# Two batches in one window: expert tiles of one beside attention and routing of the next, in a fused four-block kernel

## The chip, the cores and the metric

One core of a Trainium2 chip runs the whole kernel; the metric is device microseconds of one execution. The engines are TensorE (PE), VectorE (DVE), ScalarE (ACT), GpSimd (POOL) and SyncE (SP), each with an instruction stream of its own in program order; they meet at semaphores, and transfers run on queues that an engine issues them to.

## The reference

Eight batches of 512 tokens of 256 numbers, and a context of 1024 positions for each, go through four gated residual blocks, `x = x + tanh(g) * block(layernorm(x))`, all in fp32:

```python
x = x + tanh(g_xattn[0]) * _L0_xattn_ref(_layernorm(x), ctx_1024, ...)   # 16 heads, rotary keys, clipped softmax
x = x + tanh(g_ffn[0])   * _L0_ffn_ref(_layernorm(x), ...)               # product keys, 8 experts of 4096 a head
x = x + tanh(g_xattn[1]) * _L1_xattn_ref(_layernorm(x), ctx, ctx, mask, ...)
x = x + tanh(g_ffn[1])   * _L1_ffn_ref(_layernorm(x), ...)               # router, top 2 of 8 experts, shared expert
```

The second block, for each token and each of 4 heads, takes the best 8 of 4096 experts, fetches their hidden rows and weighs them:

```python
hg = H_all[eidx]
act = _gelu(jnp.einsum('nhkf,nf->nhk', hg, x_proj)) * probs
acc = jnp.einsum('nhk,nhkf->nf', act, hg)
```

The third block is attention without a softmax: `logits = relu(q k^T) / sqrt(dk) + mask`, `out = relu(logits v)`, with q, k and v through a relu as well. The fourth sends each token, times a sigmoid gate, to two of eight experts of width 512, `out = (silu(x w_in) * (x w_sw)) w_out`, and to a shared expert of the same form.

## The kernel before

A first stage (`rope_attention`) does the rotary attention of all batches, a second (`key_queries`) the queries, the projections and the table of 4096 x 128 hidden rows in DRAM. The third, `keys_and_layer1`, does the other three blocks and is all that the change touches.

*Keys.* A batch has 16 units, each of a tile of 128 tokens and a head. For a unit POOL issues 8 gathers (L1313), one row of 128 numbers per token each, into one of three row slots, `ROW_SLOT`. DVE multiplies the rows with the projection and sums (`dot`, L1640, L1644), ACT applies gelu (L1414), and DVE weighs the rows and adds them up (`weigh`, L1652 to L1663), which counts `used` and gives the slot to the next unit. PE transposes and projects the sums of a tile (`accT`, `keys`), DVE adds them to x (`add_keys`). Before that PE scores a batch against the subkeys (`s`), and DVE picks the best lists and experts (`lists`, `choose`).

*Attention and routing.* `RowNorm` takes statistics and normalises on DVE; POOL does the power between (`power`, L701, L704). PE makes transposes, queries, keys, values, and for 8 tiles of 128 context positions `score` (L2034) and `value` (L1951); DVE adds the mask (L1800), which SP loads. DVE chooses two experts of eight and computes places (`route_choice`, `route_places`); POOL scatters the gated rows to expert slots in DRAM (`scatter`, L1330).

*Experts.* The shared expert has `FT` = 4 steps (L1962, L1951). Then come `TILES` = 15 tiles of 128 rows: SP loads one from DRAM, PE transposes it (L1989), makes two products (L1977), ACT silu (L1474), DVE the product of both (L1762), PE transposes this (L1998) and multiplies with the output weights (L2008), with ACT copies between (L1478, L1492, L1499), and SP stores the result. PE reads the tiles' expert numbers into registers first. POOL gathers the results back by token (`results_back`, L1342) and DVE adds them (`add_results`, L1750, L1753).

*Order.* Each engine's code has a `batch(b)` that walks attention, routing, shared expert and tiles of one batch in turn. The key work of the next batches is hung on points of this walk by tables written by hand, such as:

```python
DOT_AT = {"normed": [(1, 1)], ("kt", 4): [(1, 2)], ("kt", 7): [(1, 3)], "normed2": [(1, 4)], "routed": [(1, 5)],
```

On POOL the order of a batch is power, unit 2, results of the batch before, units 3 to 5, power, units 6 and 7, scatter, units 8 to 15, and units 0 and 1 of the batch after. Tiles have double buffers for `xs`, `xsT`, `hid`, hidden transposes and `y`, several of which share memory with attention's tensors (`ctxT`, mask, logits, `qp`).

## Time and profile before

| | |
|---|---|
| median of the runs | 4211.53 us (4209.15 to 4214.47, 3 runs) |
| the profiled execution | 4212.31 us, span of the profile 4210.7 us |
| rotary attention | 0 to 1978 us |
| queries, projections, table | 1978 to 2068 us |
| keys of the first batch | 2068 to 2302 us |
| a batch of the rest | 2302 to 2543, 2543 to 2785, and so on to 4003 us |
| last batch | 4003 to 4211 us |

The trace is of one execution. PE is TensorE's matmuls, PEld its weight loads; register, branch, semaphore and DMA-issuing instructions are not counted as busy. "Idle before" is the time for which an engine stood still ahead of an instruction, with what released it; "issue" there means that the profile shows nothing that it waited for. PEclk is the granted TensorE clock as a share of full speed.

### The profile page before, as it was taken

How to read it: one execution, taken by the hardware profiler on the slowest of the kernel's cores; microseconds unless marked ns; L12 is line 12 of the kernel's file. 1: busy time of each engine (PE TensorE's matmuls, PEld its weight loads, DVE VectorE, ACT ScalarE, POOL GpSimd, SP SyncE). 2: the span in 40 equal slices, each digit the busy share in tenths (PEclk: the TensorE clock that was granted, in tenths of full speed). 3: DMA queues.
4: the chain of work that ended last, by engine and by line, in shares of the span. 5: the costliest groups of instructions: out<-in, count | busy, mean ns of one | idle time of the engine just before them, and what ended most of it. 6: DMA issues, size and time to landing. Idle time of an engine off the chain costs nothing. (4 is left out here: it accounts for less than half of the span.)

```text
span 4210.7 us, 41712 instructions
## 1 busy us (share of the span) xinstructions
PE 3518.8 (84%) x11808; PEld 1627.7 (39%) x11808; DVE 2593.5 (62%) x4568; ACT 1462.9 (35%) x2139; POOL 2417.1 (57%) x1758
## 2 busy tenths in 40 slices
PE   7999999999999999997632887787788778778877
PEld 2232332323233232323311554444444444445544
DVE  3857758485866858565575666665666666566521
ACT  3433434343434434342310242333424232342412
POOL 5647566574757556463267657565665766567410
PEclk9999999999999999998855998988989898898989
DMA  2011010101001010002386435353332534234311
GB/s 96 21 31 25 16 41 15 41 21 31 20 16 41 15 41 21 20 21 74 111 167 88 82 64 98 71 99 60 77 88 63 96 71 101 56 71 96 63 52 47
DMA packets 140463, 245.11 MB, mean 58 GB/s; under 512 B 32208, under 2 KB 88720, under 8 KB 137872
## 3 DMA queue, kind: packets, MB, share of 16 engines
q0 software_dynamic: 41216, 96.54, 15.2%
q1 hardware_dynamic: 98880, 145.78, 11.5%
q8 instruction: 116, 1.90, 0.2%
q14 instruction: 107, 0.88, 0.1%
q10 hardware_dynamic: 144, 0.00, 0.0%
HBM read 165.79 MB, written 42.86 MB: 50 GB/s over the span
## 5 line engine op out<-in xcount | busy, mean ns | idle before, releaser
L1313 POOL DMA_INDIRECT s_rows<-hidden_table,s_expert_at x1024 | 1076.1, 1051 | 678.5 <-issue 661.1
L496 DVE TENSOR_SCALAR s_probs<-ps_scores 128x1024 f32<-128x1024 f32 x512 | 616.2, 1212 | 428.4 <-PE ps_scores L615 378.8
L375 ACT ACTIVATE s_probs<-s_probs 128x1024 f32<-128x1024 f32 x512 | 541.4, 1057 | 881.9 <-DVE s_probs L496 880.1
L615 PE MATMUL ps_scores<-s_query,s_krope 64*128 64x512 f32 x2048 | 589.7, 654 | 46.5 <-DVE s_probs L496 36.7
L629 PE MATMUL ps_av<-s_probs,s_v 128*64 128x512 f32 x2048 | 554.9, 623 | 1.8 <-DVE s_oT L485 1.0
L280 POOL TENSOR_TENSOR s_pool_prob_sum<-s_pool_prob_sum,s_probs 128x1024 f32<-128x1024 f32 x192 | 453.3, 2361 | 66.3 <-ACT s_probs L375 51.4
L1762 DVE TENSOR_TENSOR s_logits<-s_logits,s_ps_b 128x512 f32<-128x512 f32 x152 | 104.5, 687 | 487.5 <-PE s_ps_b L1977 292.6
L259 POOL TENSOR_TENSOR s_krope<-s_kraw,s_cosT 128x1024 f32<-128x1024 f32 x64 | 150.5, 2351 | 411.4 <-ACT s_kraw L354 411.4
L615 PEld LDWEIGHTS ps_scores<-s_query,s_krope 64*128 64x128 f32 x2048 | 158.0, 188 | 469.3 <-issue 289.5
L1977 PE MATMUL s_ps_a<-s_w_in,s_ctxT_or_tiles 128*128 x480 | 256.1, 661 | 42.7 <-issue 31.9
L478 DVE RECIPROCAL s_recip<-s_recip 128x128 f32<-128x128 f32 x256 | 238.4, 939 | 62.6 <-ACT s_recip L352 62.6
L2008 PE MATMUL s_ps_o<-s_w_out,s_ctxT_or_tiles 128*128 x960 | 235.3, 388 | 44.2 <-PE s_ps_o L1998 43.6
L629 PEld LDWEIGHTS ps_av<-s_probs,s_v 128*64 128x64 f32 x2048 | 108.5, 136 | 368.8 <-issue 294.3
L564 PE MATMUL ps_misc<-s_wkv,s_ctxT 128*128 128x512 f32 x512 | 241.0, 608 | 0.7 <-ACT s_v L347 0.7
L574 PE MATMUL ps_misc<-s_ctxT,s_wkv 128*128 128x512 f32 x512 | 239.5, 611 | 1.9 <-ACT s_latT L343 1.0
L1977 PE MATMUL s_ps_b<-s_w_sw,s_ctxT_or_tiles 128*128 x480 | 228.8, 599 | 0.0
L263 POOL TENSOR_TENSOR s_kswap<-s_kswap,s_sinT 128x1024 f32<-128x1024 f32 x64 | 150.7, 2355 | 133.8 <-DMA s_kswap<-s_kraw 133.8
L469 DVE TENSOR_TENSOR s_prob_sum<-s_prob_sum,s_probs 128x1024 f32<-128x1024 f32 x128 | 224.0, 1750 | 0.0
L276 POOL TENSOR_TENSOR s_pool_prob_sum<-s_probs 128x1024 f32<-128x1024 f32 x64 | 153.3, 2395 | 122.8 <-DVE s_prob_sum L469 113.0
L2008 PEld LDWEIGHTS s_ps_o<-s_w_out,s_ctxT_or_tiles 128*128 128x128 f32 x960 | 172.5, 189 | 86.5 <-issue 67.9
L266 POOL TENSOR_TENSOR s_krope<-s_krope,s_kswap 128x1024 f32<-128x1024 f32 x64 | 180.7, 2824 | 5.0
L1903 PE MATMUL s_ps_m<-ident,s_acc 128*128 128x128 f32 x256 | 45.7, 335 | 164.4 <-DVE s_acc L1663 164.4
(204 smaller groups left out, 5307.1 us busy)
## 6 DMA issues: line engine op xcount, KB each, us to landing
s_kswap<-s_kraw SPq DMA_DIRECT2D x256, 128.0 KB, 2.3
s_rows<-hidden_table,s_expert_at POOLq DMA_INDIRECT x1024, 3.6
s_mask_or_rows<-in_maskT SPq DMA_DIRECT2D x64, 256.0 KB, 3.6
s_mask_or_rows<-expert_slots SPq DMA_DIRECT2D x120, 128.0 KB, 2.4
expert_results<-s_mask_or_rows SPq DMA_DIRECT2D x120, 128.0 KB, 2.1
s_context<-in_ctx POOLq DMA_DIRECT2D x8, 1024.0 KB, 5.4
s_ctxT_or_tiles<-in_ctxT SPq DMA_DIRECT2D x8, 1024.0 KB, 9.5
s_x_in<-in_x POOLq DMA_DIRECT2D x8, 512.0 KB, 4.6
```

Source lines behind the costliest of these rows:

```text
L280: nc.gpsimd.tensor_tensor(pool_sum[:], pool_sum[:], p, ALU.add).then_inc(pool_added, 1)
L375: nc.scalar.activation(p, p, ACT.Exp, scale=SCALE).then_inc(exp_done, 1)
L469: nc.vector.tensor_tensor(psum[:], pool_sum[:] if first else psum[:], probs[:, i % PROB_SLOTS, :], ALU.add).then_inc(added, 1)
L478: ins = nc.vector.reciprocal(recip[:, c], recip[:, c])
L496: nc.vector.tensor_scalar(probs[:, i % PROB_SLOTS, :], ps_s[i % SCORE_SLOTS][:], CLIP / SCALE, -CLIP / SCALE, ALU.min, ALU.max).then_inc(c ...
L564: ins = nc.tensor.matmul(out[:], ctxT[:, c, kt * P:(kt + 1) * P], wkv[:, c, INNER + h * HALF:INNER + (h + 1) * HALF], start=c == 0, stop=c ...
L574: ins = nc.tensor.matmul(out[:], wkv[:, c, t * P:(t + 1) * P], ctxT[:, c, h * HALF:(h + 1) * HALF], start=c == 0, stop=c == DC - 1)
L615: ins = nc.tensor.matmul(ps_s[i % SCORE_SLOTS][:, a * SEQ:(a + 1) * SEQ], krope[head, t % K_SLOTS, kt * P:(kt + 1) * P], query[head, t % 2 ...
L629: ins = nc.tensor.matmul(ps_av[t % 2][DHEAD * a:DHEAD * (a + 1), :], v[:, kt, col:col + DHEAD], probs[:, i % PROB_SLOTS, a * SEQ:(a + 1) * ...
L1313: nc.gpsimd.indirect_dma_start(out=rows[:, slot, k, :], out_offset=None, in_=d["table"], in_offset=bass.IndirectOffsetOnAxis(ap=expert_at[ ...
L1977: ins = nc.tensor.matmul(out[:], xsT[:, i % 2, c, :], w[:, bass.ds(e, 1), c, :].rearrange("p a f -> p (a f)"), start=c == 0, stop=c == DC - 1)
L2008: ins = nc.tensor.matmul(ps_y, hT[:, i % 2, f, :], w_out[:, bass.ds(e, 1), f, :].rearrange("p a n -> p (a n)"), start=f == 0, stop=f == FT ...
```

## The change

There are `BATCH` + 2 = 10 windows. In window b an engine does attention and routing of batch b, shared expert and tiles of batch b-1, brings back the results of b-2, and does the key work of b+1 and b+2. Five tables give each engine's order in a window: a step's value is a sort key, and the second field of its name is its batch, relative to b. Shared expert and tiles get buffers of their own (`xs`, `xsT`, `y`, `hid`, `hidT`, one each of `xsT`, `hid` and `hidT`), and one PSUM bank each for the two products, the hidden transposes and the outs; scores move to the two banks of the small jobs. The product is written over its first factor, the mask is loaded into the logits' slot and the logits are added in place, attention's relu is done in PSUM. x has three buffers, the context is loaded in two halves, the expert slots and results in DRAM exist twice (twice as many clearing transfers). A unit's dot becomes eight `tensor_tensor_reduce` of 128x128, each of which multiplies and sums. PE's step of a tile is now: transposes of the last hidden tile, products, rows of the next tile, outs of the last. Gathers are listed in halves of four. The gathers of units 0 and 1 of batch 1, a dot and the first statistics move from the prologue into window 0.

```diff
...
+PE_AT = {
+    ("shared", -1, 0): 0, ("shared", -1, 1): 3.5, ("sums", -1, 0): 7, ("shared", -1, 2): 8.7, ("accT", 0, 3): 12.2,
+    ("sums", -1, 1): 13.1, ("keys", 0, 3): 14.8, ("shared", -1, 3): 15.2, ("sums", -1, 2): 18.7, ("rows", -1): 20.4,
+    ("sums", -1, 3): 20.6, ("tile", -1, 0): 22.4, ("xT", 0, 0, 0): 26, ("xT", 0, 0, 1): 27, ("tile", -1, 1): 28,
+    ("q", 0, 0): 32.4, ("q", 0, 1): 34, ("score", 0, 0): 36, ("tile", -1, 2): 37.7, ("score", 0, 1): 43.5,
+    ("value", 0, 0): 45.2, ("score", 0, 2): 47, ("value", 0, 1): 48.7, ("tile", -1, 3): 50.4, ("score", 0, 3): 56.3,
...
+    ("tile", -1, 13): 156, ("s", 2, 3, 1): 162, ("tile", -1, 14): 163, ("tile", -1, 15): 169}
+DVE_AT = {
+    ("dot", 0, 15): 3.5, ("mult", -1, 0): 5.2, ("weigh", 0, 15): 7.5, ("mult", -1, 1): 11, ("mult", -1, 2): 14.6,
+    ("dot", 1, 0): 15, ("addk", 0, 3): 16, ("stats", 0, 0): 16.5, ("weigh", 1, 0): 19, ("mult", -1, 3): 20.5,
+    ("normed", 0, 0): 21.5, ("shared_in", -1): 24, ("results", -2): 25, ("mult", -1, 4): 26.6,
...
+    ("logits", 0, 3): 58.2, ("weigh", 1, 3): 60, ("logits", 0, 4): 61.8, ("dot", 1, 4): 66, ("mult", -1, 8): 67.4,
+    ("weigh", 1, 4): 70.5, ("logits", 0, 5): 72, ("addk", 1, 0): 74.5, ("lists", 2, 0, 0): 75.2, ("logits", 0, 6): 76.6,
+    ("dot", 1, 5): 77, ("weigh", 1, 5): 80.5, ("mult", -1, 9): 82.4, ("lists", 2, 0, 1): 85.2, ("logits", 0, 7): 87,
+    ("dot", 1, 6): 87.5, ("weigh", 1, 6): 91, ("update", 0): 92, ("stats", 0, 1): 93, ("addv", 1, 0): 95.8,
+    ("addv", 1, 1): 97, ("dot", 1, 7): 98, ("lists", 2, 1, 0): 99, ("normed", 0, 1): 100.5, ("weigh", 1, 7): 101.5,
...
+    ("weigh", 1, 13): 173, ("dot", 1, 14): 178.5, ("weigh", 1, 14): 182}
+ACT_AT = {
+    ("silu", -1, 0): 2, ("gelu", 0, 15): 5, ("silu", -1, 1): 5.5, ("silu", -1, 2): 10.7, ("accT", 0, 3): 13.1,
...
+    ("q", 0, 0): 34, ("out", -1, 0): 34.5, ("q", 0, 1): 35.7, ("exp", 1, 1): 36.5, ("gelu", 1, 1): 38,
+    ("hidden", -1, 1): 38.5, ("silu", -1, 6): 40, ("rows", -1, 3): 42, ("out", -1, 1): 44, ("queries", 2, 0): 45,
...
+    ("out", -1, 14): 171.5, ("gelu", 1, 14): 180.2}
+POOL_AT = {
+    ("gather", 1, 0, 0): 0, ("gather", 1, 0, 1): 5, ("back", -2, 0): 10, ("back", -2, 1): 15, ("power", 0, 0): 20,
+    ("gather", 1, 1, 0): 21.5, ("gather", 1, 1, 1): 26.5, ("gather", 1, 2, 0): 31.6, ("gather", 1, 2, 1): 36.6,
+    ("gather", 1, 3, 0): 41.7, ("gather", 1, 3, 1): 46.7, ("gather", 1, 4, 0): 51.8, ("gather", 1, 4, 1): 56.8,
+    ("gather", 1, 5, 0): 62, ("gather", 1, 5, 1): 67, ("gather", 1, 6, 0): 72, ("gather", 1, 6, 1): 77,
+    ("gather", 1, 7, 0): 82, ("gather", 1, 7, 1): 87, ("gather", 1, 8, 0): 92, ("power", 0, 1): 97,
+    ("gather", 1, 8, 1): 98.5, ("gather", 1, 9, 0): 103.5, ("gather", 1, 9, 1): 108.5, ("gather", 1, 10, 0): 113.6,
+    ("gather", 1, 10, 1): 118.6, ("gather", 1, 11, 0): 123.7, ("gather", 1, 11, 1): 128.7, ("scatter", 0, 0): 134,
+    ("scatter", 0, 1): 139, ("gather", 1, 12, 0): 144, ("gather", 1, 12, 1): 149, ("gather", 1, 13, 0): 154,
+    ("gather", 1, 13, 1): 159, ("gather", 1, 14, 0): 164, ("gather", 1, 14, 1): 169, ("gather", 1, 15, 0): 174,
+    ("gather", 1, 15, 1): 179}
+SP_AT = {
+    ("in", -1, 0): 0, ("in", -1, 1): 0.5, ("proj", 1, 1): 11, ("query", 2, 0): 21, ("query", 2, 1): 21.5,
+    ("in", -1, 2): 21.8, ("in", -1, 3): 26.5, ("stored", -2): 28, ("mask", 0, 0): 28.2, ("mask", 0, 1): 28.4,
...
+KEY_WORK = ("dot", "gelu", "weigh", "accT", "keys", "addk", "proj")
+
+
+def window(at, b):
 
 
     out = []
-    if lists and point in SCORES_AT:
-        out.append(("s",) + SCORES_AT[point])
-    if keys and point in ACC_AT:
-        out.append(("accT", ACC_AT[point]))
-    if keys and point in KEYS_AT:
-        out.append(("keys", KEYS_AT[point]))
+    for name in sorted(at, key=at.get):
+        kind, batch = name[0], b + name[1]
+        if 0 <= batch < BATCH and not (batch == 0 and kind in KEY_WORK):
+            out.append((kind, batch) + name[2:])
     return out
...
+JOB = {name: n for n, name in enumerate(JOBS)}
...
-        x_next, x_now = sb("x_next", [P, XT, DIM]), sb("x_now", [P, XT, DIM])
+        x_three = [sb(f"x{n}", [P, XT, DIM]) for n in range(3)]
...
-        pick = prod[:].rearrange("p (n a) -> p n a", a=TOP)
+        found = sb("found", [P, TOP * D_HIDDEN])
+        prod = found[:].rearrange("p (k f) -> p k f", k=TOP)
...
-        shared_a = sb("ctxT_or_tiles", [P, DC * CTX])
-        ctxT = shared_a[:].rearrange("p (c s) -> p c s", c=DC)
-        xsT = shared_a[:, 0:2 * DC * P].rearrange("p (n c s) -> p n c s", n=2, c=DC)
-        hT = shared_a[:, 2 * DC * P:2 * DC * P + 2 * FF].rearrange("p (n f s) -> p n f s", n=2, f=FT)
-        yg = shared_a[:].rearrange("p (k j n) -> p k j n", k=2, j=XT)
-        shared_b = sb("qp_or_gated", [P, DC * SEQ])
+        xT, ctxT = sb("xT", [P, DC, SEQ]), sb("ctxT", [P, DC, CTX // 2])
...
+        shared_b = sb("qp_or_rows", [P, DC * SEQ])
         qp = shared_b[:].rearrange("p (c s) -> p c s", c=DC)
         gated_rows = shared_b[:].rearrange("p (j n) -> p j n", j=XT)
-        shared_c = sb("mask_or_rows", [P, 2 * SEQ])
-        mask = shared_c[:].rearrange("p (n s) -> p n s", n=2)
-        xs = shared_c[:, 0:2 * DIM].rearrange("p (n s) -> p n s", n=2)
-        y = shared_c[:, 2 * DIM:4 * DIM].rearrange("p (n s) -> p n s", n=2)
-        logits = sb("logits", [P, LOGIT_SLOTS, SEQ])
-        act_in, hid = logits[:, 2, :], logits[:, 0:2, :]
...
         ps_o = ctx.enter_context(nc.psum_tensor("s3_ps_o", [P, XT, DIM], F32))
-        ps_a = [ctx.enter_context(nc.psum_tensor(f"s3_ps_a{c}", [P, HALF], F32)) for c in range(2)]
-        ps_b = [ctx.enter_context(nc.psum_tensor(f"s3_ps_b{c}", [P, HALF], F32)) for c in range(2)]
-        ps_h = ps_o[:, 0:2, :].rearrange("p a (f s) -> p (a f) s", f=2)
-        ps_y, ps_xs = ps_o[:, 2, :], ps_a[1][:, 0:DIM]
+        ps_a = ctx.enter_context(nc.psum_tensor("s3_ps_a", [P, HALF], F32))
+        ps_b = ctx.enter_context(nc.psum_tensor("s3_ps_b", [P, HALF], F32))
+        ps_h = ctx.enter_context(nc.psum_tensor("s3_ps_h", [P, HALF], F32))
+        ps_y = ctx.enter_context(nc.psum_tensor("s3_ps_y", [P, HALF], F32))
...
+            def gather(kb, u, ks, first=False):
 
...
+                for k in ks:
                     at = u * TOP + k
                     nc.gpsimd.indirect_dma_start(
                         out=rows[:, slot, k, :], out_offset=None, in_=d["table"],
                         in_offset=bass.IndirectOffsetOnAxis(ap=expert_at[:, at:at + 1], axis=0),
                     ).then_inc(gathered[slot], 16)
 
-            def scatter(b):
-
...
+                for name in window(ACT_AT, b):
+                    kind, m, *n = name
+                    if kind == "silu":
+                        i = n[0]
+                        act.wait_ge(a_ready, STEPS * m + i + 1)
+                        to = hidT if i < FT and i % 2 else hid
+                        nc.scalar.activation(to[:], ps_a[:], ACT.Silu).then_inc(a_out, 1)
+                    elif kind == "rows":
+                        act.wait_ge(xsT_made, TILES * m + n[0] + 1)
+                        nc.scalar.copy(xsT[:].rearrange("p c s -> p (c s)"), ps_a[:, 0:DIM]).then_inc(xsT_out, 1)
+                    elif kind == "hidden":
+                        act.wait_ge(hT_made, TILES * m + n[0] + 1)
+                        nc.scalar.copy(hidT[:], ps_h[:]).then_inc(hT_out, 1)
...
             def dot(kb, u):
 
-                slot, done = ROW_SLOT[u], (UNITS2 * kb + u) * WEIGH
+                slot = ROW_SLOT[u]
                 mine = slot_units(slot)
-                dve.wait_ge(gathered[slot], 16 * TOP * (len(mine) * kb + mine.index(u) + 1))
                 if u % KEY_HEADS == 0:
                     j = u // KEY_HEADS
-                    dve.wait_ge(proj_loaded[j % 2], 16 * (2 * kb + j // 2 + 1))
-                nc.vector.tensor_tensor(prod[:].rearrange("p (k f) -> p k f", f=D_HIDDEN), rows[:, slot],
-                                        proj[:, u // KEY_HEADS % 2, :].unsqueeze(1).to_broadcast([P, TOP, D_HIDDEN]),
-                                        ALU.mult).then_inc(weighed, 1)
-                dve.wait_ge(weighed, done + 1)
-                nc.vector.tensor_reduce(dots[:, u % 2, :], prod[:].rearrange("p (k f) -> p k f", f=D_HIDDEN), AX.X,
-                                        ALU.add).then_inc(dotted, 1)
-
-            def weigh(o, b, kb, u):
+                    stop_until(dve, proj_loaded[j % 2], 16 * (2 * kb + j // 2 + 1))
+                dve.wait_ge(gathered[slot], 16 * TOP * (len(mine) * kb + mine.index(u) + 1))
+                for k in range(TOP):
+                    ins = nc.vector.tensor_tensor_reduce(
+                        prod[:, k, :], rows[:, slot, k, :], proj[:, u // KEY_HEADS % 2, :],
+                        1.0, 0.0, ALU.mult, ALU.add, dots[:, u % 2, k:k + 1])
+                ins.then_inc(dotted, 1)
...
+                    elif kind == "mult":
+                        i = n[0]
+                        h = hidT if i < FT and i % 2 else hid
+                        stop_until(dve, a_out, STEPS * m + i + 1)
+                        dve.wait_ge(b_ready, STEPS * m + i + 1)
+                        nc.vector.tensor_tensor(h[:], h[:], (ps_h if i < FT and i % 2 else ps_b)[:],
+                                                ALU.mult).then_inc(h_ready, 1)
+                    elif kind == "logits":
+                        kt = n[0]
+                        name, slot = ("score", m, kt), logits[:, kt % KEY_SLOTS, :]
+                        stop_until(dve, mask_in[kt % KEY_SLOTS],
+                                   16 * (MASKS[kt % KEY_SLOTS] * m + kt // KEY_SLOTS + 1))
+                        wait_made(dve, name)
+                        nc.vector.scalar_tensor_tensor(slot, ps_m[bank(name)][:], 0.0, slot, ALU.max,
+                                                       ALU.add).then_inc(misc_out[bank(name)], 1)
...
+            def tile_hidden(m, i):
+                pe.wait_ge(h_ready, m * STEPS + FT + i + 1)
+                if i:
+                    pe.wait_ge(hT_out, TILES * m + i)
+                for f in range(FT):
+                    ins = nc.tensor.transpose(ps_h[:, f * P:(f + 1) * P], hid[:, f * P:(f + 1) * P], ident[:])
+                ins.then_inc(hT_made, 1)
+
+            def tile_products(m, i, e):
+                pe.wait_ge(xsT_out, TILES * m + i + 1)
+                pe.wait_ge(h_ready, m * STEPS + FT + i)
+                for w, out, done in ((w_in, ps_a, a_ready), (w_sw, ps_b, b_ready)):
                     for c in range(DC):
-                        ins = nc.tensor.matmul(out[:], xsT[:, i % 2, c, :],
+                        ins = nc.tensor.matmul(out[:], xsT[:, c, :],
                                                w[:, bass.ds(e, 1), c, :].rearrange("p a f -> p (a f)"),
                                                start=c == 0, stop=c == DC - 1)
                     ins.then_inc(done, 1)
 
-            def tile_rows(b, i):
-
...
+                    elif kind == "tile":
+                        i = n[0]
+                        if i == 0:
+                            expert = tile_experts(m)
+                        else:
+                            tile_hidden(m, i - 1)
+                        if i < TILES:
+                            tile_products(m, i, expert[i])
+                        if i + 1 < TILES:
+                            tile_rows(m, i + 1)
+                        if i:
+                            tile_outs(m, i - 1, expert[i - 1])
...
```

## Rows read from the trace of the kernel before

**Rows 1.** The page: busy time and share, and PE's granted clock by slices.

```profile
PE 3518.8 (84%) x11808; PEld 1627.7 (39%) x11808; DVE 2593.5 (62%) x4568; ACT 1462.9 (35%) x2139; POOL 2417.1 (57%) x1758
...
PEclk9999999999999999998855998988989898898989
```

**Rows 2.** Table by stage; columns in its first row, (x) counts instructions.

```profile
core 0: us, PE busy (x) PEld busy (x) DVE busy (x) ACT busy (x) POOL busy (x), PEclk, DMA share, GB/s
...
2543.00:2785.00 242.00, 194.06 (x644) 117.95 (x644) 151.22 (x372) 85.27 (x145) 151.24 (x145) 0.91 0.39 79
4003.00:4211.00 208.00, 160.18 (x540) 97.89 (x540) 35.48 (x80) 42.06 (x82) 24.62 (x27) 0.88 0.15 47
```

**Rows 3.** All gathers of line 1313 from 2302 to 4003.

```profile
L1313 POOL DMA_INDIRECT s_rows<-hidden_table,s_expert_at x880: 942/951/1972, 2301.8 to 3983.5; - x176
...
  issue: 598.5, 880
...
DMA to landing us min/median/max: 3.0/3.5/8.5
```

**Rows 4.** Timeline of POOL: start, duration, and in brackets its idleness before.

```profile
2655.10 0.95 POOL L1313 DMA_INDIRECT s_rows<-hidden_table,s_expert_at  x1 [0.30 <-issue]
...
2671.45 0.95 POOL L1313 DMA_INDIRECT s_rows<-hidden_table,s_expert_at  x1 [14.14 <-issue]
...
2688.33 1.58 POOL L1313 DMA_INDIRECT s_rows<-hidden_table,s_expert_at  x1 [7.12 <-issue]
```

**Rows 5.** POOL's groups of instructions in one batch, 2543 to 2785.

```profile
L1313 POOL DMA_INDIRECT s_rows<-hidden_table,s_expert_at x127 | 133.4, 1051 | 85.9 <-issue 85.9
...
L704 POOL TENSOR_TENSOR s_norm_rstd<-s_norm_rstd,minus_half 128x4 f32<-128x4 f32 x1 | 1.0, 1039 | 0.1
L701 POOL TENSOR_TENSOR s_norm_rstd<-s_norm_meanvar,epsilon 128x4 f32<-128x4 f32 x1 | 0.2, 210 | 0.0
```

**Rows 6.** Chain that ended last, in the last batch: start, duration, what.

```profile
4086.36 3.10 issue
...
4111.75 0.37 issue
4112.12 1.97 PE s_ps_o L2008 x8
4114.09 1.72 PE s_ps_a L1977 x4
...
4118.56 1.97 PE s_ps_o L2008 x8
```

**Rows 7.** Timeline of POOL: the first gather of batch 1.

```profile
2278.79 0.95 POOL L1313 DMA_INDIRECT s_rows<-hidden_table,s_expert_at  x1 [0.30 <-issue]
```

**Rows 8.** DVE's groups of instructions in one batch, 2543 to 2785.

```profile
L1640 DVE TENSOR_TENSOR s_prod<-s_rows,s_proj 128x1024 f32<-128x1024 f32 x16 | 19.6, 1222 | 0.9
L1644 DVE TENSOR_REDUCE s_dots<-s_prod 128x8 f32<-128x1024 f32 x16 | 19.5, 1220 | 0.5
L1762 DVE TENSOR_TENSOR s_logits<-s_logits,s_ps_b 128x512 f32<-128x512 f32 x19 | 13.1, 687 | 53.6 <-PE s_ps_b L1977 29.1 <-ACT s_logits L1474 20.9 <-PEq L2001 3.1
...
L1663 DVE TENSOR_TENSOR s_acc<-s_rows 128x128 f32<-128x128 f32 x15 | 4.4, 292 | 0.7
...
L1807 DVE SCALAR_TENSOR_TENSOR s_x_now<-s_x_now,gate,s_x_next 128x1024 f32<-128x1024 f32 x1 | 1.3, 1279 | 0.0
```

**Rows 9.** ACT's loads of function tables from 2302 to 4003.

```profile
L1414 ACT ACT_TABLE_LOAD x90 | 115.5, 1283 | 1.6
L1474 ACT ACT_TABLE_LOAD x77 | 98.8, 1283 | 1.5
```

**Rows 10.** Chain that ended last: the tail.

```profile
4190.20 0.38 ACT s_mask_or_rows L1499
...
4206.32 1.28 DVE s_x_now L1753
```

**Rows 11.** Timeline of DVE: one unit weighed.

```profile
2556.55 0.16 DVE L1652 TENSOR_TENSOR s_dots<-s_acts,s_prob 128x8 f32<-128x8 f32 x1
...
2559.19 0.29 DVE L1663 TENSOR_TENSOR s_acc<-s_rows 128x128 f32<-128x128 f32 x1
2559.40 0.68 DVE L1800 SCALAR_TENSOR_TENSOR s_logits<-s_ps_a,s_mask_or_rows 128x512 f32<-128x512 f32 x1
```

1030 lines of the change are left out of this document (444 added, 586 removed).

## Prediction

> **What bounds the kernel now.** I read the page first, for which engines could be a bound at all, then a table by stage, because the shares of the whole span mix the rotary attention of the first 1978 us, which the change leaves alone, with the part it rewrites. The page shows PE at 84% and POOL at 57% of the span, and PE's granted clock at nine tenths or more in the first half and mostly eight or nine tenths in the second [rows 1]. The stage table [rows 2] is where the case is decided: a batch of the second part takes 242 us, of which PE is busy 194.06 us at a clock of 0.91, DVE 151.22, ACT 85.27 and POOL 151.24. No engine is full. PE at full clock would need 194.06 x 0.91 = 177 us.
>
> POOL's busy time understates it. Each indirect transfer, one row per token, is 0.95 us when nothing disturbs it, and then 0.30 us pass before the next can start, though nothing holds it [rows 4]; the mean of one is 1.051 us [rows 5], so the pitch is 1.351 us. A batch has 144 of them (128 gathers of L1313, 8 scatters of L1330, 8 of L1342), that is 194.5 us, and two norm steps (L701 with L704, 1.3 us each [rows 5]) make 197.1. The remaining 45 us are waits: before 880 gathers of the steady seven batches POOL was idle 598.5 us in all [rows 3], and taking 0.30 off each leaves 334.5 us, 47.8 a batch. They come in lumps of 7 to 14 us before the first gather of a unit [rows 4], where the code waits for `used`, that is for DVE to have weighed the unit that held this row slot. The list of instructions puts 85.9 us of idleness on L1313 in one batch [rows 5]: 127 x 0.30 = 38 plus 48 of waits. So POOL's row fetch with its waits is as long as the batch; PE has its holes where attention, routing and norms leave it nothing to do.
>
> **The change, part by part.** It merges two batches in one window: attention and routing of batch b run beside shared expert and tiles of b-1, and every engine gets one order of its own, written as sort keys. There are ten windows. Windows 2 to 6 carry everything, 0 and 1 lack the tiles or the results of an earlier batch, 7 has no gathers, 8 only shared expert and tiles of the last batch, 9 only its results.
>
> *POOL.* Same instructions: 144 x 1.351 + 2.6 = 197.1 us a full window, 136 x 1.351 + 2.6 = 186.3 us in windows 0 and 1. The halving of a gather into fours adds no transfer. POOL is idle beyond that only where it waits: at the gathers for `used`, at the norm steps for DVE's statistics, at the scatter for routing, at the results for stores. I walked POOL's order with this pitch against the other tables' keys. Unit 0 ends at 10.7 us, the results at 21.4, the second norm step is reached at 103.5, when the tables have its statistics done at about 102.6; unit 11 ends at 142.6 and the places of the scatter are known at about 140; the last gather ends at 196. Each wait is just met. From 125 to 146 DVE's list holds some 45 us of work (two dots, two weighs, four products of 0.687 [rows 8], the places, three pieces of choice, a list) against 36 us between its keys, but POOL's pitch stretches the plan there by 8 us. I take 5.5 us of waits per full window (bounds 0 and 48, the present figure [rows 3]); it is nearer zero because each unit's weigh stands right after its dot in DVE's order, no longer at a point of the tile loop. Windows 0 and 1 get 4 and 9 us, since window 0 starts with the last row's weigh and first statistics still to come. So the full window is 202.6, window 0 190.3, window 1 195.3.
>
> *PE.* Work stays: 177 us at full clock, plus 3.1 us in which it loads the expert numbers into registers [rows 6], now once a window and in the middle of it. Between 180 and 194 (its clock as now), under 202.6, with its work spread over the window instead of holes between phases. The products, transposes and outs of a tile are reordered so that the transposes of the hidden tile precede the next products; the 0.37 us that PE now waits after them each tile [rows 6] goes. A tile was 4118.56 - 4112.12 = 6.44 us, and falls to 6.07, or to 5.82 if the 0.25 us goes too by which its outs group (1.97) exceeds a products group of as many columns (1.72 [rows 6]); I take 5.84. The single buffers for `xsT` and `hid` are covered by PE's other steps: a copy or a product (0.687 us [rows 8]) lies beside products of 3.4 us. If that cover fails, PE waits 0.7 to 1.3 us per tile, 10 to 20 us a window, which PE's slack of 10 to 20 just holds.
>
> *DVE.* The dot was a multiply of 1.222 and a reduction of 1.220 us [rows 8], 2.5 us with gaps. It becomes eight multiply-and-sum instructions of 128x128, an operation that this trace does not show. Nearest: the 128x128 two-input add, 0.293 us [rows 8], and from its start to the next instruction's 0.21 us [rows 11]. Bounds: 8 x 0.21 = 1.7 us; at half rate, going by the slope between 128 and 1024 elements, (1.279 - 0.292) / 896 = 1.1 ns each, 8 x (0.29 + 0.14) = 3.4 us. I take 8 x 0.29 = 2.3, being the row for the same shape: 0.2 us a unit gained, 3 us a window, and none of it on POOL's path, since a unit is fetched in 10.8 us. The weigh stays at 2.9 us (from 2556.55 to 2559.48 [rows 11]). DVE needs some 148 of 202 us. The trace disagrees for the plain form: the 128x1024 one with both inputs in SBUF took 1.279 us, no more than 5% over the multiply [rows 8].
>
> *ACT.* Silu writes straight into the hidden buffer; relu of attention stays in PSUM. Function tables are loaded 1.283 us a time, 90 and 77 times for gelu and silu in seven batches [rows 9] and some 20 for two others, about 27 a batch; counting switches in ACT's new order gives 29 a window. That is 3 us more on an engine with 85 of 242: nothing.
>
> *DMA and prologue.* The masks go directly into the logits slots, the context comes in halves, the clearing of slots has 8 transfers for 4, on SP, before anything needs it. Nothing lies on POOL's path; a queue that SP blocks by waiting for an `in` or a `back` delays masks by some us. The first gather of batch 1 starts at 2278.79 [rows 7], and I keep that as the start of window 0.
>
> *The end.* Window 7 has PE as its bound: the last batch's own PE work was 160.18 us at 0.88 [rows 2], 141 at full clock, plus 3.1, and it starts some 13 us late, until the last row has landed (3.5 [rows 3]), been dotted, weighed (2.9) and added: 157. Window 8: four shared steps of three groups of 1.72 [rows 6], 20.7, register load 3.1, 15 tiles x 5.84 = 87.6: 111.4, say 112. After the last outs the tail stays: 4190.20 to the end at 4210.7 [rows 10], 20.5. Sum 290 (bounds 270 and 310).
>
> **Sum.** 2278.8 + 190.3 + 195.3 + 5 x 202.6 + 290 = 3967.4 of span; the profiled run was 1.6 us above its span (4212.31 over 4210.7), so 3969, call it 3970. That run stands 0.8 us over the median 4211.53, which does not matter here.
>
> On contention: most gathers take 0.951 us, the mean 1.051 [rows 3, 5], so some 0.10 is lost to something. The Trainium skill, SBUF — State Buffer, "Who interferes with whom", says that a DVE instruction with two SBUF inputs contends with a GpSimd instruction that reads SBUF. If that is the 0.10, and it grows with DVE's share (151 of 242 to 148 of 200, so 0.12), a window is 3 us longer and the time 3990. That lies in the range.
>
> **Rivals.**
> *POOL never waits.* W = 197.1: five windows x 5.5 less, and window 1's 9: 3969 - 36, about 3935. For it: the walk meets each wait within 1 to 3 us; against: any engine late by more costs POOL at once. Chance 0.25. The forecast (200 to 210 a window) has 0.45.
>
> *DVE and PE hold each other up.* The fused dot at half rate, 3.4 us for 2.5, on a DVE list that is already overbooked by 9 us around the scatter, delays products, so PE and the weighs. 16 x 0.9 = 14 us a window: 217, and (217 - 202.6) x 7 = 101: about 4070. For it: the new operation is not in the trace; against: rows of the same shape. Chance 0.20.
>
> *The slot waits stay.* POOL's 48 us of waits per batch come from weighs queued behind other DVE work, and in the new order each weigh stands behind products of tiles and logits that wait for PE, and PE for them: if a late weigh costs POOL as much as now, a window is 197.1 + 48 = 245 and windows 0 and 1 are 235. Then 2278.8 + 2 x 235 + 5 x 245 + 290 + 1.6 = 4265, 1.3% slower. It decides from a mean window of (4210.7 - 2278.8 - 290) / 7 = 234.6, that is 38 to 48 us of waits. Against: three row slots serve 10.8 us units, and dot plus weigh need 5.5. Chance 0.10.
>
> **Numbers.** The likeliest is 3970, its own range 3950 to 4010. For 8 in 10 the range takes the first rival whole and the second: 3900 to 4080. A difference under 0.2% cannot be told from none. Faster: 0.45 + 0.25 + 0.20 less a little, 0.89; the same 0.02; slower 0.09.
>
> **What would show it.** In the profile after: the gaps before L1313's successor beyond 0.30 us sum to under 10 us a window (right) or 40 (third rival); POOL starts a batch's first gather every 203 us; PE's clock near 1.0 in windows 2 to 6; the mean of the fused instruction 0.29 (0.43 for the second rival) and no rise in DVE's waits for it; the stretch behind the last gather 290 us. Wrong I would be if DVE's idle time stood before weighs and products in turn while POOL waits, or if windows 7 and 8 did not shrink to PE's own work.

## The result and the profile after

The changed kernel takes 4029.33 us (median of 4 runs, 4020.3 to 4039.14): 0.9565 of the time before, 95% interval 0.9539 to 0.9591. That is some 184 us less than the 4213.0 us of the kernel before beside it (median of 4 runs; the first three are those of the table above). 3970 had been forecast, with 3900 to 4080 as the range and 3950 to 4010 as the forecast's own, which the time misses. The profiled run, with a span of 4037.5 us, is the slowest of the four (4039.14); the sums below are made against it.

The table by stage of the kernel after, cut at the first gathers of batches 1 to 7 (POOL's windows 0 to 6) and 0.3 us behind the end of the last gather:

```profile
core 0: us, PE busy (x) PEld busy (x) DVE busy (x) ACT busy (x) POOL busy (x), PEclk, DMA share, GB/s
2295.35:2491.07 195.72, 97.62 (x265) 58.68 (x266) 126.90 (x576) 32.13 (x63) 145.20 (x141) 0.69 0.59 73
2491.07:2699.32 208.25, 180.85 (x647) 110.96 (x645) 139.76 (x596) 88.10 (x147) 140.96 (x141) 0.96 0.45 86
2699.32:2914.26 214.94, 182.44 (x644) 112.91 (x644) 142.39 (x598) 87.99 (x147) 148.44 (x148) 0.93 0.60 91
2914.26:3122.66 208.40, 179.91 (x644) 111.42 (x644) 142.56 (x598) 88.11 (x147) 149.65 (x149) 0.95 0.48 94
3122.66:3333.88 211.22, 185.43 (x644) 113.74 (x644) 141.95 (x598) 87.99 (x147) 150.43 (x148) 0.93 0.66 93
3333.88:3549.43 215.55, 182.97 (x644) 113.10 (x644) 142.26 (x598) 88.11 (x147) 148.96 (x148) 0.94 0.57 91
3549.43:3748.12 198.69, 171.56 (x625) 107.07 (x626) 118.16 (x466) 83.05 (x137) 148.46 (x148) 0.94 0.62 96
3748.12:4037.50 289.38, 254.92 (x932) 157.81 (x930) 58.58 (x132) 73.69 (x148) 33.59 (x36) 0.95 0.17 54
```

Against [rows 2] a batch's work now takes 199 to 216 us instead of 242, at a PE clock of 0.93 to 0.96 instead of 0.91. Before, a batch cut in the same way, from gather to gather, took 245 to 249 us. Windows 2 to 6 (2699.32 to 3748.12) average 209.8 us. Only the first four of them are full, with 212.5 in the mean: window 6 has no lists and scores of a next batch, and DVE is busy for 118 us in it instead of 142. Busy POOL (149.2 in the mean of the five) and 144 x 0.30 for the gaps behind its transfers leave 17.4 us of waits in each. POOL's idle time in these five windows, the 0.30 us gaps included, is put down to:

```profile
POOL s_rows L1327 <- issue: 227.0, 634, 6.9
POOL expert_slots L1353 <- issue: 36.4, 40, 7.9
POOL s_norm_rstd L701 <- DVE s_norm_meanvar L696: 24.5, 5, 8.5
```

So some 7 us a window stand before gathers, where [rows 3] gave 48, and some 5 each before the scatter (36.4 - 40 x 0.30) and before the second norm step. The waits stand at fixed places. POOL's timeline of window 3, at the first gather of unit 15:

```profile
3112.58 0.94 POOL L1327 DMA_INDIRECT s_rows<-hidden_table,s_expert_at  x1 [6.85 <-issue]
```

The fused instruction and the gathers, all of them, from the page's costliest groups:

```profile
L1327 POOL DMA_INDIRECT s_rows<-hidden_table,s_expert_at x1024 | 1037.3, 1013 | 417.1 <-issue 397.0
...
L1604 DVE CUSTOM_DVE_ANT_0 s_found<-s_rows,s_proj 128x128 f32<-128x128 f32 x1024 | 229.1, 288 | 160.7 <-DMA s_rows<-hidden_table,s_expert_at 141.0
```

A fused instruction takes 0.288 us with a pitch of 0.21, so a dot 1.8 us; gathers fell from 1.051 us [rows 5] to 1.013; and DVE now stands before the dots waiting for rows, which it did not before (0.9 us a batch [rows 8]). The chain that ended last shows a tile in window 8: its hidden transposes follow each other at 5.82 us.

```profile
3950.04 0.44 PE s_ps_h L1931 x4
...
3955.86 0.44 PE s_ps_h L1931 x4
```

### The profile page after: what moved, and what is told of

It reads as the page before. It is cut to its first block and busy times, and to the rows that moved or that the text cites. A ratio compares the mean times of both kernels' runs of the same rounds, so it can differ in the third digit from the quotient of the medians.

```text
span 4037.5 us, 43398 instructions
## 1 busy us (share of the span) xinstructions
PE 3437.2 (85%) x11808; PEld 1589.1 (39%) x11808; DVE 2515.1 (62%) x6360; ACT 1457.3 (36%) x2134; POOL 2380.3 (59%) x1758
## 5 line engine op out<-in xcount | busy, mean ns | idle before, releaser
L1327 POOL DMA_INDIRECT s_rows<-hidden_table,s_expert_at x1024 | 1037.3, 1013 | 417.1 <-issue 397.0
L1604 DVE CUSTOM_DVE_ANT_0 s_found<-s_rows,s_proj 128x128 f32<-128x128 f32 x1024 | 229.1, 288 | 160.7 <-DMA s_rows<-hidden_table,s_expert_at 141.0
L1770 DVE TENSOR_TENSOR s_hid<-s_hid,s_ps_b 128x512 f32<-128x512 f32 x136 | 93.3, 686 | 325.7 <-PE s_ps_b L1939 280.6
L1939 PE MATMUL s_ps_a<-s_w_in,s_xsT 128*128 x480 | 245.9, 638 | 33.4 <-issue 33.4
L1949 PE MATMUL s_ps_y<-s_w_out,s_hidT 128*128 x960 | 228.5, 381 | 6.0 <-ACT s_hidT L1464 6.0
L1939 PE MATMUL s_ps_b<-s_w_sw,s_xsT 128*128 x480 | 231.1, 604 | 0.0
L1949 PEld LDWEIGHTS s_ps_y<-s_w_out,s_hidT 128*128 128x128 f32 x960 | 173.5, 190 | 30.6 <-issue 11.7
```

Source lines behind the costliest of these rows:

```text
L1327: nc.gpsimd.indirect_dma_start(out=rows[:, slot, k, :], out_offset=None, in_=d["table"], in_offset=bass.IndirectOffsetOnAxis(ap=expert_at[ ...
L1604: ins = nc.vector.tensor_tensor_reduce(prod[:, k, :], rows[:, slot, k, :], proj[:, u // KEY_HEADS % 2, :], 1.0, 0.0, ALU.mult, ALU.add, do ...
L1939: ins = nc.tensor.matmul(out[:], xsT[:, c, :], w[:, bass.ds(e, 1), c, :].rearrange("p a f -> p (a f)"), start=c == 0, stop=c == DC - 1)
L1949: ins = nc.tensor.matmul(ps_y[:, 0:DIM], hidT[:, f * P:(f + 1) * P], w_out[:, bass.ds(e, 1), f, :].rearrange("p a n -> p (a n)"), start=f ...
```

## Experiments

Two theories went in: A, POOL's chain of fetches and waits sets the window; B, the coupled in-order lists of DVE and PE set it and POOL waits for them. In the table of the fourteen kernels, *start* is the first gather of batch 1, *six windows* the time from the first gather of batch 2 to 0.3 us behind the end of the last gather, *gather* the mean duration of a gather, all from one profiled execution each. The ratio is to the time before; a_rows6, a_outs2 and a_weigh4 have two runs each, the others four or more.

| kernel | ratio, 95% interval | start | six windows | gather |
|---|---|---|---|---|
| before | 1 | 2278.8 | 1468.1 | 1.051 |
| after | 0.9565 (0.9539 to 0.9591) | 2295.4 | 1257.1 | 1.013 |
| a_prologue | 0.9525 (0.9506 to 0.9544) | 2273.6 | 1264.2 | 1.008 |
| a_slots | 0.9507 (0.9489 to 0.9525) | 2288.6 | 1236.1 | 1.010 |
| a_late | 0.9624 (0.9593 to 0.9654) | 2295.9 | 1269.0 | 1.001 |
| a_scatter | 0.9604 (0.9587 to 0.9620) | 2297.4 | 1263.0 | 1.012 |
| a_rows6 | 0.9480 (0.9450 to 0.9511) | 2298.9 | 1217.2 | 0.994 |
| a_outs2 | 0.9509 (0.9481 to 0.9537) | 2301.5 | 1246.0 | 0.999 |
| a_weigh4 | 0.9530 (0.9513 to 0.9548) | 2297.5 | 1243.3 | 0.972 |
| a_unfused | 0.9636 (0.9617 to 0.9655) | 2299.8 | 1270.8 | 1.074 |
| b_fused | 0.9917 (0.9893 to 0.9941) | 2296.9 | 1429.4 | 1.001 |
| a_weigh | 0.9575 (0.9547 to 0.9602) | 2306.3 | 1248.8 | 0.966 |
| a_spa | 0.9467 (0.9440 to 0.9495) | 2269.1 | 1232.2 | 1.011 |
| a_spaw | 0.9442 (0.9427 to 0.9456) | 2262.0 | 1225.3 | 0.968 |

**The late start (a_prologue).** SP issues the query tiles of batch 1 behind 24 loads of expert weights, and these began at 2144 us instead of 2123, behind the second half of the context and the doubled clearing. The query tiles came at 2260.7 us instead of 2220.3.

```diff
-                if e == 5:
+                if e == 4:
                     stop_until(sp, used, 2 * KEY_HEADS)
                     proj_tile(0, 3)
+                if e in (3, 4):
+                    stop_until(sp, misc_made, JOB["s", 1, e - 3, QC - 1] + 1)
+                    query_tile(1, e - 1)
```

> The changed kernel with two query tiles of batch 1 and one projection tile of batch 0 issued by SP between the expert weights instead of behind them. Theory A for the prologue (SP's queue holds up the lists, these DVE, DVE the last weighs): the wait of 35 us before unit 15 of batch 0 falls under 12, the first gather of batch 1 comes at 2270 to 2282 instead of 2295, the time falls by 12 to 25 us. Theory B (DVE is late there by its own work): first gather within 5 us of 2295.

The first gather of batch 1 came at 2273.55, 21.8 us earlier, the ratio fell by 0.004, some 17 us. So the place of these tiles in the queue held up the start; part is given back, in window 0, where the first norm step waits 12.2 us for 9.1, and after it. How much of the lateness is due to context and clearing is not settled: b_fused, below, has neither change, and its query tiles came late too, at 2234.3, and its first gather of batch 1 at 2296.9.

**One wait taken away (a_slots).** Unit 15 shares row slot 1 with unit 13, two units back, while units 3 to 14 look three back; the kernel before has the same slots.

```diff
-                slot, (prior, batches) = ROW_SLOT[u], unit_before(u)
+                n = UNITS2 * kb + u
+                slot = n % ROW_SLOTS
...
-                    if not (first and batches):
-                        stop_until(pool, used, UNITS2 * (kb - batches) + prior + 1)
+                    if n >= ROW_SLOTS:
+                        stop_until(pool, used, n - ROW_SLOTS + 1)
```

> The changed kernel with the three row slots handed out in turn over all batches (slot = running number of the unit modulo 3), so that unit 15 no longer shares a slot with unit 13 of its own batch. Theory A (POOL's chain of fetches and waits sets the window): the wait of 6.8 us before the first gather of unit 15 goes in windows 1 to 5, windows fall from 210 to about 203, the time by 25 to 45 us to 3985 to 4005. Theory B (the coupled DVE and PE lists set it): the wait moves to other gathers or norm steps, windows stay at 208 to 212, the time within 8 us of 4029.

The wait went, and 24 us with it: the six windows are 21 us shorter, of the 5 x 6.8 = 34 us of waits that stood there. In windows 1 to 5 the waits before gathers fall by 33 us, those before the norm step grow by 6, and the windows are 26 us shorter; window 6 is 5.6 us longer. That is just short of theory A's 25 to 45 us, and far from B's 8.

**Two waits moved (a_late).** The keys of POOL's second norm step and scatter set behind four more gathers.

```diff
-    ("gather", 1, 7, 0): 82, ("gather", 1, 7, 1): 87, ("gather", 1, 8, 0): 92, ("power", 0, 1): 97,
+    ("gather", 1, 7, 0): 82, ("gather", 1, 7, 1): 87, ("gather", 1, 8, 0): 92, ("power", 0, 1): 100,
...
-    ("scatter", 0, 1): 139, ("gather", 1, 12, 0): 144, ("gather", 1, 12, 1): 149, ("gather", 1, 13, 0): 154,
+    ("scatter", 0, 1): 139, ("gather", 1, 12, 0): 133, ("gather", 1, 12, 1): 149, ("gather", 1, 13, 0): 154,
```

> The changed kernel with POOL's second norm step and its scatter listed half a unit (four gathers, 5.3 us) later. Theory A: the waits before L701's second step and before the scatter, 3 to 8 us each, fall to 0 to 3, windows by 6 to 9 us, the time by 30 to 55 us. Theory B: attention of the batch and the results come later by as much, the waits turn up before later gathers, the time within 8 us of 4029.

Slower, by 0.006. POOL's timeline has no wait before the scatter any more, but one before unit 12 and a longer one before unit 15:

```profile
3058.12 0.94 POOL L1327 DMA_INDIRECT s_rows<-hidden_table,s_expert_at  x1 [4.68 <-issue]
...
3109.69 0.94 POOL L1327 DMA_INDIRECT s_rows<-hidden_table,s_expert_at  x1 [9.35 <-issue]
```

Theory A falls here, for this place in the list: filling POOL's waits with its own work gains nothing, because the weighs that free the slots come no sooner. But a later scatter also brings the next window's tiles later, so the next run moves it alone.

**The scatter alone (a_scatter).** The chain that ended last runs in window 3 over PE, then DVE, then from 3091 us over POOL's last gathers into the next window, which suggested a ring that the scatter's place lengthens. So it alone was moved, behind unit 13.

```diff
-    ("gather", 1, 10, 1): 118.6, ("gather", 1, 11, 0): 123.7, ("gather", 1, 11, 1): 128.7, ("scatter", 0, 0): 134,
-    ("scatter", 0, 1): 139, ("gather", 1, 12, 0): 144, ("gather", 1, 12, 1): 149, ("gather", 1, 13, 0): 154,
+    ("gather", 1, 10, 1): 118.6, ("gather", 1, 11, 0): 123.7, ("gather", 1, 11, 1): 128.7, ("scatter", 0, 0): 163,
+    ("scatter", 0, 1): 163.5, ("gather", 1, 12, 0): 144, ("gather", 1, 12, 1): 149, ("gather", 1, 13, 0): 154,
```

> The changed kernel with the scatter listed on POOL behind the gathers of unit 13 instead of ahead of unit 12; nothing else moved. Ring theory (the period is a ring through the engines: places, scatter, the gathers of units 12 to 15 behind it on POOL, the last row's weigh and norm, attention, routing, places): the scatter's wait of 5 to 8 us goes, 10.5 us of transfers leave the stretch between the places and units 12 and 13, windows fall by 5 to 12 us, the time by 30 to 70 us to 3960 to 4000. List theory (DVE's and PE's lists alone set the window and POOL waits for weighs anyhow): the waits reappear ahead of units 12 to 15, windows stay within 3 us, the time within 12 us of 4029.

0.9604, no gain, and some 16 us slower by ratios whose intervals just overlap: the ring theory falls. The list theory had the six windows right (1 us each more), and its bound of 12 us is missed by a little. The waits stand before units 12, 13 (5.11 us) and 15, as it had said:

```profile
3075.03 0.95 POOL L1327 DMA_INDIRECT s_rows<-hidden_table,s_expert_at  x1 [5.11 <-issue]
```

**Each engine relieved in turn (a_rows6, a_outs2, a_weigh4).** How much does the window fall for work taken from POOL, from PE and from DVE?

```diff
+                    if kb >= 2 and k >= 6:
+                        continue
```

> The changed kernel with 6 gathers a unit instead of 8 from batch 2 on (the last two rows of a unit keep what a former unit left there, so the sums of these batches are left incomplete). POOL issues 32 transfers or 42 us less in windows 1 to 6. Theory A (POOL's chain sets the window): windows 1 to 6 fall by 15 us or more, to the next bound at 190 to 195, the time by over 90 us. Theory B (the coupled lists of DVE and PE set it, POOL waits for them): windows fall by under 8 us, and POOL's waits grow to 45 to 60 us a window.

```diff
-                for f in range(FT):
-                    ins = nc.tensor.matmul(ps_y[:, 0:DIM], hidT[:, f * P:(f + 1) * P],
+                for f in range(2):
+                    ins = nc.tensor.matmul(ps_y[:, 0:DIM], hidT[:, f * P:(f + 1) * P],
```

> The changed kernel with the outs of a tile summed over 2 of 4 hidden blocks (half of the last product of each expert tile is left out): PE has 15 x 0.86 = 13 us less a window. Theory A: windows 2 to 6 stay within 3 us, and only window 8 shrinks, by 13 us: the time falls by 13 to 30 us. Theory B: windows 1 to 6 fall by 6 to 13 us each as well, the time by 60 to 100 us.

```diff
-                nc.vector.tensor_tensor(r, r, dots[:, n, :].unsqueeze(2).to_broadcast([P, TOP, D_HIDDEN]),
-                                        ALU.mult).then_inc(weighed, 1)
-                dve.wait_ge(weighed, done + 2)
-                nc.vector.tensor_tensor(r[:, 0:4], r[:, 0:4], r[:, 4:8], ALU.add).then_inc(weighed, 1)
+                nc.vector.tensor_tensor(r[:, 0:4], r[:, 0:4],
+                                        dots[:, n, 0:4].unsqueeze(2).to_broadcast([P, 4, D_HIDDEN]),
+                                        ALU.mult).then_inc(weighed, 2)
```

> The changed kernel with only rows 0 to 3 of a unit weighed and summed (rows 4 to 7 are left out of the sum): DVE has 16 x (0.61 + 0.69) = 21 us less a window, nothing else changes but some holding up of gathers. So far 42 us off POOL gave 6.6 us a window and 13 us off PE 2.5. If DVE's list is the one that sets the window, this gives 10 us or more a window and 80 us or more in all; if the three lists hold each other up in turn, 4 to 8 a window, 30 to 60 us in all.

42 us off POOL gave 6.6 us a window ((1257.1 - 1217.2) / 6). The 13 us reckoned for PE were 9 by its busy time in windows 1 to 6, as its granted clock was 0.92 there beside 0.94; they gave 1.8 us a window (the 24 us that a_outs2 gained are those of windows 7 and 8, 289.4 to 264.7). The 21 us reckoned for DVE were 19 by its busy time, and gave 2.3. The first speaks against A, the second against B, the third is below either bound set for it; the latter two are near the spread between executions of one kernel (4020 to 4039 us). So no engine's own work, relieved alone, is the period; two engines close behind each other would look the same, and no run relieved two at once. In a_rows6 POOL's waits grow to 54 us a window from 17.4, as B had foreseen: 318.2 - 481 x 0.30 = 174 us before gathers in five windows, 35 in each, the rest before scatter and norm step. 15 us of them stand before unit 15, for the slot of unit 13 that a_slots takes out of the way; what POOL's relief gives without this wait was not run. Gathers of batches 3 to 7 in a_rows6, their issue waits and landing (minimum, median, maximum):

```profile
  issue: 318.2, 481
...
DMA to landing us min/median/max: 3.0/3.7/9.7
```

With all 8 rows a unit, a_outs2 has 3.0, 4.2 and 14.5 there, and before it was 3.0, 3.5 and 8.5 [rows 3]. DVE, which takes its list in order, stands and waits meanwhile. What the dots of windows 2 to 6 wait for in the kernel after, in all and how often:

```profile
  DMA s_rows<-hidden_table,s_expert_at: 63.1, 17
```

That is 12.6 us a window (28.6 in five windows, so 5.7, in a_rows6), and behind a waiting dot stand the tiles' products and so PE. But most of it is not late landing. 40 of the 63 us stand before the five dots of unit 15, at a window's start, and all 28.6 of a_rows6 too. There the rows landed 3.1 to 3.7 us after the start of the unit's last gather, which is the usual time: POOL had begun the unit late, after its own wait of 6.8 us. The timeline around the start of window 4 shows POOL's last gather of unit 15, the dot that waits for it, and PE behind the product that stands behind this dot:

```profile
3121.41 0.94 POOL L1327 DMA_INDIRECT s_rows<-hidden_table,s_expert_at  x1 [0.30 <-issue]
...
3124.50 0.29 DVE L1604 CUSTOM_DVE_ANT_0 s_found<-s_rows,s_proj 128x128 f32<-128x128 f32 x1 [7.70 <-DMA s_rows<-hidden_table,s_expert_at]
...
3127.09 3.75 PE L1895 MATMUL s_ps_o<-s_w_out_shared,s_hid 128*128 128x256 f32 x8 [7.63 <-DVE s_hid L1770]
```

Rows that landed late (9.4 to 14.2 us) cost DVE 12.6 us in all five windows together, before units 3 to 6.

**The fusion (a_unfused, b_fused).** Undone in the kernel after, and done alone in the kernel before.

```diff
-                for k in range(TOP):
-                    ins = nc.vector.tensor_tensor_reduce(
-                        prod[:, k, :], rows[:, slot, k, :], proj[:, u // KEY_HEADS % 2, :],
-                        1.0, 0.0, ALU.mult, ALU.add, dots[:, u % 2, k:k + 1])
-                ins.then_inc(dotted, 1)
+                nc.vector.tensor_tensor(prod, rows[:, slot],
+                                        proj[:, u // KEY_HEADS % 2, :].unsqueeze(1).to_broadcast([P, TOP, D_HIDDEN]),
+                                        ALU.mult).then_inc(multiplied, 1)
+                dve.wait_ge(multiplied, UNITS2 * kb + u + 1)
+                nc.vector.tensor_reduce(dots[:, u % 2, :], prod, AX.X, ALU.add).then_inc(dotted, 1)
```

> The changed kernel with the dot as a multiply and a reduction of 128x1024 again, as before the change. By the prediction's sum the fusion saves DVE 0.2 us a unit off the path: time within 12 us of 4029, with a dot of 2.5 us instead of 1.8. If DVE's late dots and weighs are what POOL waits for (both theories allow it), windows grow by 2 to 6 us and the time by 15 to 40.

> The kernel before with the fused dot alone, nothing interleaved. In the changed kernel undoing the fusion cost 30 us. If the fusion's share of the change's 184 us is its own, this kernel is 20 to 45 us faster than before (4170 to 4195), with gathers of 1.00 to 1.02 us instead of 1.051; if it pays only where the lists are packed, under 12 us.

The edit of b_fused is the same, the other way round, in the old order. It is worth 0.0083 alone, and 0.9636 x 0.9917 = 0.9556 beside 0.9565 measured: in the total, fusion and interleaving add up, at about a fifth and four fifths of the change. Stage by stage they do not. The fusion shortens the six windows by 38.7 us in the old order and by 13.7 in the new; the totals agree because b_fused starts 18 us later than the kernel before. Gathers are 1.074 us without and 1.013 with the fusion, 1.051 and 1.001 in the old order. What holds them shows in a_unfused, POOL's timeline first, then DVE's:

```profile
2970.45 1.97 POOL L1328 DMA_INDIRECT s_rows<-hidden_table,s_expert_at  x1 [0.30 <-issue]
```

```profile
2970.37 1.22 DVE L1604 TENSOR_TENSOR s_found<-s_rows,s_proj 128x1024 f32<-128x1024 f32 x1
```

The gather that starts just behind the start of a multiply takes 1 us more. Laid over each other, DVE's and POOL's timelines of a_unfused from 2300 to 3740 us show when that happens. 93 gathers began within a multiply: they took 1.518 us in the mean, at most 1.970, and all but one of them ended 0.81 us or a little more behind the end of the multiply, however early in it they had begun. 54 gathers began before a multiply and ran into it: 0.949 us in the mean, at most 0.957. 86 began within the reduction: 0.949, which is what one takes with no DVE work beside it. So a gather that begins within a multiply is held to its end, and one that began before it is not. In the kernel after, 149 gathers that began within a fused instruction took 0.976.

**The weigh in small pieces (a_weigh).** If length is what matters, the weigh's multiply over 1024 and add over 512 columns can be cut as well.

```diff
+                d_of = lambda k: dots[:, n, k:k + 1]
+                for k in range(2):
+                    nc.vector.tensor_scalar(r[:, k], r[:, k], d_of(k), None, ALU.mult).then_inc(weighed, 1)
+                for k in range(2, TOP):
+                    dve.wait_ge(weighed, done + k)
+                    nc.vector.scalar_tensor_tensor(r[:, k % 2], r[:, k], d_of(k), r[:, k % 2], ALU.mult,
+                                                   ALU.add).then_inc(weighed, 1)
...
+                dve.wait_ge(weighed, done + 9)
+                nc.vector.tensor_tensor(acc[:, u % KEY_HEADS, :], r[:, 0], r[:, 1], ALU.add).then_inc(used, 1)
```

> The changed kernel with the weighing of a unit as eight instructions of 128x128 that scale and add and one that adds both halves, instead of a multiply over 128x1024 and adds over 128x512 and 128x256. If long DVE instructions are what slows gathers, as the overlaps in the traces so far say, a gather's mean falls from 1.015 to under 0.98 us, 4 to 6 us of POOL's time a window. Theory A: the time falls by 25 to 45 us; theory B: by under 15, POOL's waits growing by what its gathers save.

A gather's mean is 0.966, near the undisturbed 0.95. The time is the same: POOL's waits grow, to 24.3 us in the mean of windows 1 to 6 from 18.9, as theory B had it, and these windows are only 1.4 us shorter each. In the profiled execution the start is 10.9 us later, which uses that up.

**Put together (a_spa, a_spaw).** a_spa has slots and prologue, and on DVE and ACT the shared expert's first two steps ahead of the last unit's dot and gelu:

```diff
-    ("dot", 0, 15): 3.5, ("mult", -1, 0): 5.2, ("weigh", 0, 15): 7.5, ("mult", -1, 1): 11, ("mult", -1, 2): 14.6,
+    ("dot", 0, 15): 3.5, ("mult", -1, 0): 3.3, ("weigh", 0, 15): 7.5, ("mult", -1, 1): 3.4, ("mult", -1, 2): 14.6,
...
-    ("silu", -1, 0): 2, ("gelu", 0, 15): 5, ("silu", -1, 1): 5.5, ("silu", -1, 2): 10.7, ("accT", 0, 3): 13.1,
+    ("silu", -1, 0): 2, ("gelu", 0, 15): 5, ("silu", -1, 1): 4.5, ("silu", -1, 2): 10.7, ("accT", 0, 3): 13.1,
```

> The changed kernel with slots in turn, the query tiles between the weights, and on DVE and ACT the first two steps of the shared expert ahead of the dot and gelu of the last unit. The first two gave 24 and 17 us alone. Together and added 41: 3985 to 3995. The third removes PE's wait of 8 us at a window's start: under theory B, which makes PE and DVE the bound, windows fall by 2 to 6 us more, to 3950 to 3980; under theory A they don't.

0.9467 is what the two edits give when added (0.9565 - 0.0040 - 0.0058), so the third gives nothing that these runs can tell, though the 5.2 to 8.3 us for which PE stood before the first shared sum at each window's start are gone. a_spaw adds the weigh of a_weigh.

> The changed kernel with slots in turn, query tiles between the weights, the shared expert's first two steps ahead of the last dot, and the weigh in nine small instructions. The first three together measured 0.9467 of the time before. The weigh alone measured no gain (0.9575 beside 0.9565), by the list theory because POOL only waits longer; with one of its waits gone the shorter DVE list should give 1 to 2 us a window: 0.942 to 0.947 of the time before, 3970 to 3995 us. If POOL is the bound after the slots' waits are gone, its 6 us a window come through: 0.937 to 0.942.

0.9442 (median 3982.91 us): better than the changed kernel by 1.2 to 1.3%, intervals apart, and the fastest of all runs. The step from a_spa, 0.0025, is within both intervals' reach.

## Why the prediction came out as it did

The forecast's direction and its wide range held; its size did not: 184 us came where 243 were forecast. Term by term against the profiled span, 4037.5 for 3967.4, which is 70 us:

- *Start of window 0*: kept at 2278.8 [rows 7], measured 2295.35, 16.6 us. The prediction called the doubled clearing and the halved context harmless "on SP, before anything needs it". SP's queue itself was the resource: the expert weights began 21 us later and the query tiles behind them came 40 us later, and a_prologue shows that these held up the start. That clearing and context alone are to blame is not shown, since b_fused, without them, starts as late.
- *Windows 0 and 1*: 190.3 and 195.3 forecast, 195.7 and 208.3 measured, 18.4 us together.
- *Windows 2 to 6*: 5 x 202.6 = 1013 forecast, 1048.8 measured, 35.8 us. The two errors in it go against each other: the mean gather is 1.017 there, not 1.051, which gives 4.9 us a window back, and the waits are 17.4 us, not 5.5. This is the step that failed, "each wait is just met": the walk through the sort keys took rows to land, and DVE to come by, at the planned times. It had no wait before unit 15, which looks only two units back for its slot; this wait, 6.8 us in windows 1 to 5, is worth 24 us (a_slots). The sum also took window 6 for a full one, which it is not.
- *End*: 290 forecast, 289.4 measured; a tile 5.84 forecast, 5.82 measured. Its parts are 154 for window 7, 115 for window 8 and 20.5 behind them, where 157, 112 and 20.5 were forecast, so the exact sum is in part luck.

The picture behind the sum failed as well. The prediction made POOL the bound and the rest slack. a_rows6 took 42 us off POOL and moved the window by 6.6; a_late and a_scatter took POOL's waits away at one place and found them at another. PE relieved and DVE relieved give less still. So the in-order lists hold each other up; that this sets the window is what is left, and no run shows it alone. The new link that the trace shows in numbers is DVE's wait for rows, 12.6 us a window where there was next to nothing before. Two thirds of it stand before unit 15, where POOL was late and not the rows. a_slots loosens this link, and that gave 24 us. Which link closes the rest of the period stays open: the scatter's place is excluded, the landing times were not tested by themselves.

Of the signs that the prediction named, the waits before gathers (under 10 us a window), the fused instruction's 0.29 and the last stretch came. The others did not: POOL began a batch every 210 us and not every 203, PE's clock stayed at 0.93 to 0.95 in windows 2 to 6 instead of near 1.0, and DVE waited more before the fused instruction.

*The fused dot* was costed at 2.3 us between 1.7 and 3.4; it takes 1.8, so the second rival's condition did not come. Half rate, which the Trainium skill's Vector Engine (DVE) Microarchitecture Reference, "Points that are easy to get wrong", gives for the class `S2S2D2_STT` with both inputs in SBUF and not bf16, is not seen: 0.288 us beside 0.292 for the plain add of the same shape [rows 8]. The profile names the instruction CUSTOM_DVE_ANT_0, and no run here shows that it is of that class. That nothing of it lay on POOL's path was wrong: undoing it cost 0.0071, some 30 us.

*Contention.* The excess of 0.10 us per gather was expected to grow with DVE's share; it fell to 0.06, as cutting one long instruction into eight short ones outweighed the denser list. Without the fusion it is 0.12 (a_unfused, 1.074), the figure that the prediction had reckoned. The rule in the Trainium skill, SBUF — State Buffer, "Who interferes with whom", that a DVE instruction with two SBUF inputs contends with a GpSimd instruction that reads SBUF while a reduction does not, agrees with the gathers that began within the multiply (1.518 us) and within the reduction (0.949). What the prediction missed is that the hold lasts to the end of the DVE instruction, and so shrinks with its length.

*The first rival*, POOL never waiting, did not occur; *the third*, slot waits carried over, held in part: 6.8 us at unit 15, in all but one of the windows from 1 on.

## What to carry to other kernels

When batches are interleaved until two engines are nearly full (here PE at 86% of a window and POOL, with its gaps, at 92%), a sum over one engine is a floor, not a forecast: add what the in-order lists cost each other, and look first for the buffer that is handed on over the shortest distance (here unit 15's slot). Before blaming a late transfer for a wait, compare its landing with the usual one: it may have been issued late. Before leaving loads "off the path", count what is queued behind them on the same queue. Test a wait by removing its reason: taking away unit 15's slot wait paid, moving the scatter did not. If the wait turns up elsewhere, the engine that waits is not the one that is late.

## What the runs showed of the hardware

A gather on POOL that began within DVE's 128x1024 multiply, which has two inputs in SBUF, was held to the end of the multiply and ended 0.82 us behind it (median of 93 in a_unfused); one that had begun before it was not held (54, at most 0.957 us). Gathers that began within the same multiplications took 0.976 us in the mean where these were cut into pieces of 128 columns, and 1.518 where they were one of 1024.

Gathers of 128 rows landed later as they came more densely: median 3.5 us and at most 8.5 before, 4.2 and 14.5 in a_outs2 at 0.999 us a gather in windows of 208 us, and 3.7 and 9.7 in a_rows6, with three quarters of the gathers and the other transfers as they were. That the density does it, and no other transfer of the fuller window, is not shown beyond this.
